# Row scales read from PSUM, more rows gathered one stage earlier, and drained scatters in a graph network kernel

## The diff under test

Row scales: at the start of passes two and three VectorE copies the 25 scales into PSUM, and `scale` reads them there for the tiles that `scales_in_psum` names. Second groups: those of tiles 0, 4, 8, 12, 16 and 20 are gathered in pass three, and none of the early steps is left for the last stage; the six second groups are then loaded by plain transfers. First rows: ScalarE, behind the last message rows, requests the loads of tile 0's first two groups. Scatters: GpSimd waits after every eight of them until they have landed. Not shown: larger index tiles and DRAM buffer for the six groups (`e_second`, `e_swin`, `second_rows`), and a buffer of its own, `x_rows`, for windows beyond one a tile.

```diff
@@ -22,7 +22,8 @@
 NG = SLOTS // GS
 FEW = 5
 CHUNKS = TILES // FEW
-SECOND = GS * CHUNKS - 1
+SECONDS = range(0, TILES - 4, 4)
+NS = len(SECONDS)
 PARTS_OF = (0, 9), (9, 18), (18, TILES)
 BLK = 3
 NBLK = SLOTS // BLK
...
@@ -302,6 +304,7 @@
     p_n = [p_mid[:, D:2 * D], p_mid[:, 2 * D:3 * D]]
     p_s = p_mid[:, 3 * D:4 * D]
     p_b = [p_top[:, 0:D], p_top[:, D:2 * D]]
+    p_scale = p_top[:, 2 * D - TILES:2 * D]
     p_acc = p_low[0][:, 0:2 * G]
     p_o = p_low[1]
     p_w = [p_mid[:, 2 * b * D:2 * b * D + GS * G] for b in range(2)]
...
@@ -456,18 +459,22 @@
 
     def early_step(j, c):
 
-        n = j * CHUNKS + c
-        return n + (n >= SECOND)
+        return j * CHUNKS + c
+
+    def second_step(t):
+
+        return GS * CHUNKS + SECONDS.index(t)
 
     def early_gathered(s):
 
-        return 16 * sum(GS if n == SECOND else FEW for n in range(s % 3, s + 1, 3))
+        return 16 * sum(FEW if n < GS * CHUNKS else GS for n in range(s % 3, s + 1, 3))
 
     def slots_gathered(t, g):
 
         if g == 0:
             return 16 * (t // 2 + 1)
-        return 16 * GS * (t // 2 + (0 if g == 1 and t % 2 == 0 else 1))
+        loaded = len([s for s in SECONDS if s <= t and s % 2 == t % 2]) if g == 1 else 0
+        return 16 * GS * (t // 2 + 1 - loaded)
 
     def node_rows(t):
 
...
@@ -788,20 +795,26 @@
                 if t >= 2:
                     sp.wait_ge(s_gd, 3 * NG * (t - 2) + 3)
                 c, i = t // FEW, t % FEW
-                if i == 0:
+                if t == 1 or i == 0:
                     for j in range(GS):
                         s = early_step(j, c)
                         sp.wait_ge(s_est[s % 3], loads_of(s, 3))
                 sp.dma_start(msg_slots[t % 2][:, 0:GS, :], early_rows[:, c, :, i * G:(i + 1) * G].rearrange("j p k -> p j k")).then_inc(s_g[0][t % 2], 16)
 
+            def load_second(t):
+                s = second_step(t)
+                sp.wait_ge(s_est[s % 3], loads_of(s, 3))
+                sp.wait_ge(s_gd, 3 * (NG * (t - 2) + 1) + 3)
+                sp.dma_start(msg_slots[t % 2][:, GS:2 * GS, :],
+                             second_rows[SECONDS.index(t), :, :].rearrange("p (j k) -> p j k", j=GS)).then_inc(s_second, 16)
+
             sp.wait_ge(s_acc, AGGS)
             extras(sp, extra_round)
-            load_early(0)
-            sp.wait_ge(s_est[SECOND % 3], loads_of(SECOND, 3))
-            sp.dma_start(msg_slots[0][:, GS:2 * GS, :], second_rows.rearrange("p (j k) -> p j k", j=GS)).then_inc(s_second, 16)
             for t in range(TILES):
                 if t + 1 < TILES:
                     load_early(t + 1)
+                if t + 1 in SECONDS:
+                    load_second(t + 1)
                 if 1 <= t < TILES - 2:
                     load_window(t + 2)
                 load_extra(t)
...
@@ -880,6 +893,10 @@
                         if k:
                             pool.wait_ge(s_scat[(k + 1) % 2], 16 * PIECE * ((k + 1) // 2))
                         load_rows(k + 1)
+                    if j == PIECE // 2:
+                        pool.wait_ge(s_scat[k % 2], 16 * (PIECE * (k // 2) + j))
+                    elif j == 0 and k:
+                        pool.wait_ge(s_scat[(k - 1) % 2], 16 * PIECE * ((k + 1) // 2))
                     pool.indirect_dma_start(
                         out=by_src, out_offset=bass.IndirectOffsetOnAxis(ap=place_i[:, k * PIECE + j:k * PIECE + j + 1], axis=0),
                         in_=scat_row[:, k % 2, j, :], in_offset=None).then_inc(s_scat[k % 2], 16)
...
@@ -891,22 +908,25 @@
 
             def extra_round(q):
                 wait_alone(pool, s_xl, q * 32)
+                for s in range(GS * CHUNKS + NS - 3, GS * CHUNKS + NS):
+                    pool.wait_ge(s_est[s % 3], loads_of(s, 3))
                 for j in range(SLOTS):
-                    gather(msg_slots[0], x_win, j, s_xg)
+                    gather(x_rows, x_win, j, s_xg)
                 wait_alone(pool, s_xd, q * X_DVE)
 
             for half in range(2):
                 pool.wait_ge(s_scat[half], 16 * PIECE * PIECES // 2)
             pool.wait_ge(s_ps, AGGS)
             edges_of = by_src[0:TILES * WIN, :].rearrange("(t p j) k -> p t j k", t=TILES, j=SLOTS)
-            pool.dma_start(e_swin, edges_of[:, 0, GS:2 * GS, :]).then_inc(s_ewin[0], 16)
+            few = by_src[0:4 * NS * WIN, :].rearrange("(a b p j) k -> p a b j k", a=NS, b=4, j=SLOTS)[:, :, 0, GS:2 * GS, :]
+            pool.dma_start(e_swin.rearrange("p a j k -> p a (j k)"), few.rearrange("p a j k -> p a (j k)")).then_inc(s_ewin[0], 16)
             for n, (lo, hi) in enumerate(PARTS_OF):
                 pool.dma_start(e_win[:, lo:hi, :, :].rearrange("p t j k -> p t (j k)"),
                                edges_of[:, lo:hi, 0:GS, :].rearrange("p t j k -> p t (j k)")).then_inc(s_ewin[n], 16)
             for n, (lo, hi) in enumerate(PARTS_OF):
                 pool.wait_ge(s_ewin[n], 16 if n else 32)
                 if n == 0:
-                    pool.tensor_copy(e_second, e_swin[:, :, PAY_DST].bitcast(I32)).then_inc(s_eidx, 1)
+                    pool.tensor_copy(e_second, e_swin[:, :, :, PAY_DST].bitcast(I32)).then_inc(s_eidx, 1)
                 pool.tensor_copy(e_idx[:, lo:hi, :], e_win[:, lo:hi, :, PAY_DST].bitcast(I32)).then_inc(s_eidx, 1)
 
             def gather_slot(s, j, idx):
...
@@ -914,11 +934,11 @@
                     out=e_rows[s % 3][:, j, :], out_offset=None, in_=msg_table[:, :],
                     in_offset=bass.IndirectOffsetOnAxis(ap=idx, axis=0)).then_inc(s_eg[s % 3], 16)
 
-            def gather_early(j, c, some=range(FEW)):
+            def gather_early(j, c):
                 s = early_step(j, c)
-                if s >= 3 and 0 in some:
+                if s >= 3:
                     pool.wait_ge(s_est[s % 3], loads_of(s - 3, 3))
-                for i in some:
+                for i in range(FEW):
                     gather_slot(s, i, e_idx[:, c * FEW + i, j:j + 1])
 
             def store_early(j, c):
...
@@ -926,18 +946,20 @@
                 pool.wait_ge(s_eg[s % 3], early_gathered(s))
                 pool.dma_start(early_rows[j, c, :, :].rearrange("p (t k) -> p t k", t=FEW), e_rows[s % 3][:, 0:FEW, :]).then_inc(s_est[s % 3], 16)
 
-            def gather_second():
-                pool.wait_ge(s_est[SECOND % 3], loads_of(SECOND - 3, 3))
+            def gather_second(t):
+                s = second_step(t)
+                pool.wait_ge(s_est[s % 3], loads_of(s - 3, 3))
                 for j in range(GS):
-                    gather_slot(SECOND, j, e_second[:, j:j + 1])
-
-            def store_second():
-                pool.wait_ge(s_eg[SECOND % 3], early_gathered(SECOND))
-                pool.dma_start(second_rows.rearrange("p (j k) -> p j k", j=GS), e_rows[SECOND % 3]).then_inc(s_est[SECOND % 3], 16)
+                    gather_slot(s, j, e_second[:, SECONDS.index(t), j:j + 1])
+
+            def store_second(t):
+                s = second_step(t)
+                pool.wait_ge(s_eg[s % 3], early_gathered(s))
+                pool.dma_start(second_rows[SECONDS.index(t), :, :].rearrange("p (j k) -> p j k", j=GS), e_rows[s % 3]).then_inc(s_est[s % 3], 16)
 
             pool.wait_ge(s_eneed, 1)
             steps_of = [(j, c) for j in range(GS) for c in range(CHUNKS)]
-            for n, (j, c) in enumerate(steps_of[:SECOND]):
+            for n, (j, c) in enumerate(steps_of):
                 if c == 0:
                     need = pool.value_load(e_need[0:1, j:j + 1], min_val=1, max_val=TILES)
                     wait_alone(pool, s_rows, need)
...
@@ -946,27 +968,20 @@
                     store_early(*steps_of[n - 1])
             need = pool.value_load(e_need[0:1, GS:GS + 1], min_val=1, max_val=TILES)
             wait_alone(pool, s_rows, need)
-            gather_second()
-            store_early(*steps_of[SECOND - 1])
-            store_second()
-
-            def late(n):
-
-                j, c = steps_of[SECOND + n // (FEW + 1)]
-                if n % (FEW + 1) < FEW:
-                    gather_early(j, c, (n % (FEW + 1),))
+            for t in SECONDS:
+                gather_second(t)
+                if t:
+                    store_second(t - 4)
                 else:
-                    store_early(j, c)
+                    store_early(*steps_of[-1])
+            store_second(SECONDS[-1])
 
             for t in range(2):
                 pool.wait_ge(s_mst[t], loads_of(TILES - 1 - t))
             extras(pool, extra_round)
             for t in range(TILES):
                 pool.wait_ge(s_win[t % 3], loads_of(t, 3))
-                for g in range(1 if t else 2, NG):
-                    n = (t - 8) * (NG - 1) + g - 1
-                    if 0 <= n < (GS * CHUNKS - SECOND) * (FEW + 1):
-                        late(n)
+                for g in range(2 if t in SECONDS else 1, NG):
                     if t >= 2:
                         pool.wait_ge(s_gd, 3 * (NG * (t - 2) + g) + 3)
```

(39 more changed lines are left out.)

## What the kernel has to compute

```python
x = _layernorm(x + _L0_gnn_ref(x, Ws_self, Ws_neigh, bs, src, dst))       # x: 3125 x 512
x = _layernorm(x + _L1_gnn_ref(x, src, dst, edge_attr_20, edge_weight, edge_attr_4, ...))

def _L0_gnn_ref(x, Ws_self, Ws_neigh, bs, src, dst):                      # 53125 edges
    inv_deg = (1.0 / jnp.clip(deg, 1.0))[:, None]
    for l in range(3):
        neigh = segment_sum(h[src], dst) * inv_deg
        h = h @ Ws_self[l] + neigh @ Ws_neigh[l] + bs[l]                  # relu but for the last
    return h

def _L1_gnn_ref(x, idx_i, idx_j, f_ij, rcut_ij, Yr_ij, ...):
    hs = xs @ w_in2f_s / sqrt(B);  hv = einsum('nbc,bf->nfc', xv, w_in2f_v) / sqrt(B)
    s, v = hs[idx_j], hv[idx_j]                                           # 128 numbers an edge
    Wf = ((ssp(f_ij @ W1 + b1) @ W2 + b2) * rcut_ij[:, None]).reshape(-1, F, 6)
    edge = products of s, v, Yr_ij and Wf
    agg = segment_sum(edge, idx_i)
    ... two output products, with ssp between them
```

## Baseline

| | before |
|---|---|
| measured time | 1935.67 us (1934.34 to 1936.17) |
| profiled execution: its time / its span | 1934.63 us / 1932.7 us |
| TensorE / VectorE / ScalarE / GpSimd busy | 1839.2 / 1293.5 / 594.1 / 1117.3 us |
| scatters, L883 | 416, busy 502.8 us, mean 1209 ns |
| early gathers, L913 | 156, busy 197.6 us, mean 1267 ns |
| gathers of the last stage, L888 | 294, busy 312.0 us, mean 1061 ns |
| row scaling of a full plane, L1637 | 69, mean 3391 ns |
| first group of the last stage, L1941 | starts at 1497.40 us after 12.33 us without work on VectorE, released by the load of the early rows |
| request of that load by SyncE | 1493.76 us |
| last message rows ready on ScalarE | 1488.82 + 0.28 us |

### One profiled run, no edit

The page is one execution under the profiler, slowest core; times in us unless marked ns, Lnnn a source line. Parts: engine busy times, 40 slices in busy tenths (PEclk is TensorE's granted clock), DMA queues, the critical chain, the costliest instruction groups (busy, mean ns, idle before and its releaser), DMA issues. The chain is left out here.

```text
span 1932.7 us, 23594 instructions
## 1 busy us (share of the span) xinstructions
PE 1839.2 (95%) x8259; PEld 1169.5 (61%) x8259; DVE 1293.5 (67%) x1889; ACT 594.1 (31%) x1380; POOL 1117.3 (58%) x1030
## 2 busy tenths in 40 slices
PE   7999999999999999999999999799998999899996
PEld 3445555555455555555555556566666778788885
DVE  5999998788864434334433444455552999999997
ACT  1456632100000000000000000011112888888884
POOL 4500000000058878888888888588887777777772
PEclk9999999999999999999999999899998999999998
DMA  4265565533345425444444434465564344434441
GB/s 153 96 195 171 195 225 151 155 104 111 94 137 141 139 73 169 139 115 133 121 124 114 134 90 149 155 194 190 190 198 132 100 114 114 120 107 107 106 117 48
DMA packets 235894, 261.90 MB, mean 136 GB/s; under 512 B 130677, under 2 KB 173279, under 8 KB 235772
## 3 DMA queue, kind: packets, MB, share of 16 engines
q1 hardware_dynamic: 201740, 204.68, 34.7%
q0 software_dynamic: 34032, 55.66, 10.8%
HBM read 172.52 MB, written 87.69 MB: 135 GB/s over the span
## 5 line engine op out<-in xcount | busy, mean ns | idle before, releaser
L1188 PE MATMUL low<-table,abuf 125*125 125x512 f16 x3750 | 837.7, 380 | 4.3 <-DVE abuf L1637 4.3
L1188 PEld LDWEIGHTS low<-table,abuf 125*125 125x125 bf16 x3750 | 507.4, 137 | 308.0 <-issue 29.4
L883 POOL DMA_INDIRECT by_src<-scat_row,sort x416 | 502.8, 1209 | 126.1 <-issue 118.6
L1024 PE MATMUL mid<-wbuf,h_t 128*125 128x512 f32 x1200 | 560.0, 604 | 14.9 <-DVE st_out L1683 12.2
L888 POOL DMA_INDIRECT table<-msg_table,wbuf x294 | 312.0, 1061 | 92.6 <-issue 91.4
L1024 PEld LDWEIGHTS mid<-wbuf,h_t 128*125 128x125 f32 x1200 | 216.0, 190 | 225.2 <-issue 199.7
L1693 DVE SCALAR_TENSOR_TENSOR y<-low,inv_deg,st_in 125x512 f32<-125x512 f32 x75 | 56.3, 751 | 430.6 <-PE low L1188 307.4
L875 POOL TENSOR_TENSOR scat_row<-scat_row 128x64 f32<-128x64 f32 x26 | 11.4, 439 | 466.1 <-DVE sort L1817 465.6
L1637 DVE TENSOR_TENSOR abuf<-abuf,row_scale 125x3125 bf16<-125x3125 bf16 (+4 forms) x87 | 256.0, 2947 | 0.2 <-DMA abuf<-adj 0.2
L1222 PE MATMUL low<-table,wbuf 128*125 128x256 f32 x900 | 210.4, 384 | 26.9 <-ACT table L1422 26.8
L913 POOL DMA_INDIRECT sort<-msg_table,sort x156 | 197.6, 1267 | 57.7 <-issue 57.4
(11 more groups left out here) (220 smaller groups left out, 1687.1 us busy)
## 6 DMA issues: line engine op xcount, KB each, us to landing
abuf<-adj SPq DMA_DIRECT2D x75, 781.2 KB, 5.0
adj<-table SPq DMA_DIRECT2D x25, 781.2 KB, 4.5
states<-st_out SPq DMA_DIRECT2D x75, 256.0 KB, 2.1
st_in<-states SPq DMA_DIRECT2D x75, 256.0 KB, 4.8
flips<-y_flip SPq DMA_DIRECT2D x48, 256.0 KB
h_t<-flips SPq DMA_DIRECT2D x192, 64.0 KB
early_rows<-sort POOLq DMA_DIRECT2D x30, 320.0 KB, 2.8
table<-early_rows SPq DMA_DIRECT2D x25, 384.0 KB, 6.7
```

What stands on the lines that cost most here:

```text
L883: pool.indirect_dma_start(out=by_src, out_offset=bass.IndirectOffsetOnAxis(ap=place_i[:, k * PIECE + j:k * PIECE + j + 1], axis=0), in_=sc ...
L1024: last = pe.matmul(to[0:TN, :], h_t[i % 2][:, k, 0:TN], weights[l % 2][:, a, k, :], start=k == 0, stop=k == KC - 1)
L1188: last = pe.matmul(p_agg[k % 2][0:TN, :], a_tile[k % 3][:, a, :], table[ps % 2][0:TN, a, h, :], start=a == 0 and h == 0, stop=a == TILES - ...
```

## Measured

Change in run time: +0.27%.

The change made the kernel slightly slower: 1942.26 us in the median of 42 runs, against 1938.84 us for 42 runs of the kernel before. The ratio is 1.0027 with a 95% interval of 1.0018 to 1.0037, about 5 us; the medians alone lie 3.4 us apart, because some runs of the changed kernel are longer (up to 1961.64 us, against 1943.93 before). The profiled execution of the changed kernel took 1941.39 us, its span is 1939.5 us.

What follows compares the result with a forecast made beforehand. TensorE was taken as gapless through passes two and three except one 10.17 us idle, and TensorE, VectorE and GpSimd as near full in the last stage. Gains 9 + 3 + 10 = 22 us gave 1913 us, range 1901 to 1928.

Steps and rivals of the forecast that it cites:

- an idle TensorE in pass three: Pass three, TensorE waiting for lists that depend on the last scatter: 8 to 10 of 10.17 us idle would go.
- an early request: Start of the last stage: first rows requested about 4 us earlier, so VectorE's first group can start about 3 us sooner.
- a shorter period in the last stage: Last stage: with 264 gathers instead of 299, a tile takes 16.1 to 16.3 us instead of 16.6, saving 8 to 11.
- The scatters: GpSimd's 416 scatters: scales in PSUM return about 90 us, 51 drains cost 70 to 95; end 10 to 20 us earlier.
- 90 against 70 to 95: Scatters: about 90 us returned by scales in PSUM, against 51 new drains at about 1.8 us each, less where preparation overlaps.
- finished in time: Pass three, GpSimd: about 50 us from stretched gathers pays 44 us for 35 added ones, so gathering should still end in time.
- a floor of 15.9 us a tile: Last stage: GpSimd's 12 stretched gathers filled the 16.6 us period; VectorE, busy 209.88 of 220.00 us, is the next floor.

## Afterwards

### Why the prediction was wrong

The forecast was 1913 us, 22 us faster, by three gains: 9 us from an idle TensorE in pass three, 3 us from an early request, 10 us from a shorter period in the last stage. The kernel became about 5 us slower (ratio 1.0027). The main cause is that the change contains two costs which together exceed its gains. Gathering five more second groups in pass three costs 10.7 us net: with those five put back alone, the ratio to the kernel before fell from 1.0027 to 0.9972. The drains, GpSimd's waits for landing after every eight scatters, cost 7.4 us: with them alone taken out it fell to 0.9989. With both out it is 0.9938, nearly the sum: what is left of the change gains 12 us, and the two costs take 17. By the intervals each single cost is known to within 4 us.

**The scatters: mechanism right, balance wrong.** The step said that the scatters stretch beside VectorE's row scaling because both its operands are in SBUF, that scales in PSUM end this, and that the net of about 90 us returned against 70 to 95 us of drains leaves the scatters 10 to 20 us earlier. The stretch did go: a scatter beside the scaling went from 4.12 to 0.97 us. The Trainium skill states this rule on the page "SBUF — State Buffer", section "Who interferes with whom": an instruction of VectorE with two SBUF inputs contends with one of GpSimd that reads SBUF, and one with at most one SBUF input, outside certain modes, does not. The traces agree, with an indirect transfer issued by GpSimd as the instruction that reads SBUF: 78 scatters beside scalings from PSUM took at most 1.06 us. But the return was mis-sized: 70.6 us in place of 90, since the scales are read from PSUM only from the third tile of pass two on, and the scatters begin in pass one. Ten scatters beside scalings that still read SBUF kept 27 us of the stretch; the mean stayed at 1039 ns over a median of 972, 28 us over 416 scatters. The 51 drains waited 94.4 us, at the top of the forecast. The last scatter was issued 3.6 us later instead of 10 to 20 earlier, and the idle time grew from 10.17 to 11.85 us. The forecast's own terms, 90 against 70 to 95, allowed anything from 5 us later to 20 earlier; it counted only the favourable end, and took 9 us from it. And the drains protect no speed here: without them the mean scatter took 1036 ns against 1039.

**Even early scatters did not by themselves give 9 us.** With the scales in PSUM alone the last scatter was issued 77.6 us earlier and the idle time vanished, but the kernel gained only 5.2 us. GpSimd now requested the index lists at the boundary of the two passes, the first residual rows landed 5.8 us later, and TensorE lost time there at a granted clock of 0.69. With the request held back by some 18 us the same kernel gained 0.77% (ratio 0.9923), close to 15 us (12 by the medians). That is more than half of the forecast gain, and it was hidden behind a transfer, not behind an engine. The changed kernel does not meet this collision, because its drained scatters end behind the boundary; taking its drains out alone brings the collision in, with 6.89 us of idle TensorE.

**Pass three: "finished in time" was the step that failed most dearly.** It set 50 us of returned stretch against 35 x 1.26 = 44 us of added gathers. The mean early gather fell from 1267 to 998 ns against a median of 952 (955 now), which returns (1.267 - 0.952) x 156 - (0.998 - 0.955) x 186 = 41 us. Added were the 44 us, six stores with their issue, about 0.9 us each, and a wait of 3.25 us for the last gather (1.19 before). GpSimd's stretch from the first early gather to the last store grew from 256.1 us (1234.11 to 1490.18) to 265.8 us (1238.92 to 1504.67), and it began 4.8 us later. Before, it ended 3.3 us ahead of its first gather of the last stage. There were 3.3 us of slack to spend, and 14.5 were spent: the first gather of the last stage came 12.9 us later, and VectorE stood still for 8.91 us in tile 0.

**The last stage: the floor was read wrongly.** The step took GpSimd's unbroken row of gathers for the limit and VectorE's 209.88 busy us of 220 for a floor of 15.9 us a tile. A plain period was 16.63 us before and is 16.63 us now, with GpSimd idle for up to 7.6 us at a time. Cutting 1.3 us of VectorE's work out of each tile (the sum over three components left out) brought 16.20 us, and before that cut VectorE had no wait in the stretch but 0.32 us a tile, so VectorE set it. The floor came out too low because the stretch of 220 us contained several tiles with extra waits; in the changed kernel, without them, VectorE is busy 213.05 us, 16.1 us a tile, and the steady 0.32 us of waiting for TensorE's filters belongs to the period. The rows of GpSimd had no slack and no wait either, which looked like a bound and was a tie. What GpSimd did cost before was one early step of five gathers and a store standing in the last stage, 4.1 us in four tiles of 17.1 to 18.2 us, and 1.4 us in tile 2, of unknown cause. The change won these back, 5.5 us in place of the forecast 8 to 11. Moving the five further second groups bought 0.6 us in 20 tiles, for some 7 of the 8.9 us lost at the start.

**The early request: right.** VectorE's first group started 5.6 us after ScalarE's last instruction on the message rows began, instead of 8.6. The forecast was 3 us.

Open: why the drains were put in, how much better the drain-free kernel with one second group would be with the lists requested later, and what VectorE waited for in tile 2 before.

### What to carry to other kernels

Work that is moved ahead must fit before the stage where its engine is needed next; take the slack from the timeline at that point (here 3.3 us), not from its busy share, and count stores and last waits with it. A gapless engine is a bound only if no other engine is gapless with the same period: compare the period of an undisturbed tile with the work of each engine in that tile, not in a stretch that has disturbed ones. And when a long wait is removed, look at what the freed engine will issue at that moment, since its transfers can land on a boundary where every microsecond counts.

### What the runs showed of the hardware

- The rule on the operands is sharp in the traces. GpSimd's scatter took 4.12 us beside a 3.41 us VectorE product with both inputs in SBUF and 0.97 us beside the same product (3.40 us) with one input in PSUM; of 78 such scatters in the changed kernel the longest took 1.06 us. The PSUM operand cost VectorE nothing.
- A wait for the landing of a scatter just issued cost 1.85 us on average (51 waits, 94.4 us); undrained, 416 scatters at one per 1.27 us did not lengthen (1036 against 1039 ns).
- An idle of a few microseconds on TensorE can cost more than itself. After 5.80 us the same eight matmuls took 3.62 us instead of 1.89, at a granted clock of 0.69 over 11 us, while after 2.0 us in the run with the late request the clock stayed at 1.00 between 1178 and 1190 us. The idle alone does not give the price: at 745 us the same 16 matmuls took 10.16 us after 2.80 us of idle in one kernel and 7.13 us after 3.38 us in another.
